# A third tile's output sums in the queries' banks, and earlier turned pieces, at the end of attention

### Which function is being tuned?

```python
q = (_rmsnorm(x @ wq_a.T, q_a_ln_w) @ wq_b.T).reshape(B, S, H, QHD)   # B=4, S=512, H=32, QHD=128
kv = (_rmsnorm(ckv, kv_a_ln_w) @ wkv_b.T).reshape(B, S, H, NOPE + VD)
...
scores = jnp.einsum('bqhd,bkhd->bhqk', q_full, k_full) * softmax_scale
scores = jnp.where(causal[None, None], scores, jnp.finfo(scores.dtype).min)
attn = jax.nn.softmax(scores, axis=-1)
out = jnp.einsum('bhqk,bkhd->bqhd', attn, v).reshape(B, S, H * VD)
return out @ wo.T
```

### Which lines change?

In the last four units (u from 124) a product of tile 2 with kt = 0 to 3 is issued between the scores' first and second parts. The products of tiles 0 and 1 with kt = 0 to 3 are issued in units 128 to 131, before 129 to 132. The fifth weight tile (kt = 4) of all three tiles is issued in unit 132, inside attention's block. The transposed pieces p = 0, 1, 2 of each tile are now issued in units 42 to 54, 74 to 86 and 106 to 118; before, p = 0 was issued in units 123 to 125, p = 1 in units 130 to 132, and p = 2 and 3 in the next block, where only p = 3 is left.

```diff
--- before.py
+++ after.py
@@ -569,7 +569,7 @@
     G = 3
     EARLY = 6
 
-    AHEAD = 4
+    AHEAD = 5
 
     def __init__(self, nc, root, mwd, od, ms):
         def sem(what):
@@ -1915,6 +1915,11 @@
                     e.matmul(ps, qh, kT[1][:, k0:k0 + M], start=False, stop=False)
                     e.matmul(ps, ql, kT[0][:, k0:k0 + M], start=False, stop=False)
                     c += M
+                if part == 0 and u >= NU - 4:
+
+                    w.wait_ge(s_qn, NU)
+                    w.wait_ge(s_qm, NU)
+                    ow.pe_product(e, w, 2, u - NU + 4)
             w.wait_ge(s_hide, 2)
             for part in range(3):
                 n = 3 * u + part
@@ -1951,13 +1956,11 @@
                 qu.pe_query(e, w, x, s_wb)
             if u >= 0 and there(u + 2):
                 turn_q(u + 2)
-            if NU < u <= NU + ow.AHEAD:
+            if NU <= u < NU + ow.AHEAD:
                 w.wait_ge(s_exp, 3 * NU)
                 w.wait_ge(s_bias, 2 * NU)
-                w.wait_ge(s_qn, NU)
-                w.wait_ge(s_qm, NU)
-                for j in range(ow.G):
-                    ow.pe_product(e, w, j, u - NU - 1)
+                for j in range(2 if u < NU + 4 else ow.G):
+                    ow.pe_product(e, w, j, u - NU)
 
     def act(e):
         w = Waits(e)
@@ -2121,13 +2124,12 @@
                 store_o(u - LAG - 2)
             if u == NU // 2:
                 ow.sp_load(e, w, ow.EARLY)
-            if u == NU - 5:
-
-                w.wait_ge(s_ot[0], 16 * 15)
-            if NU - 5 <= u < NU - 5 + ow.G:
-                ow.sp_turn_piece(e, u - NU + 5, 0)
-            if NU + 2 <= u < NU + 2 + ow.G:
-                ow.sp_turn_piece(e, u - NU - 2, 1)
+            for p in range(3):
+                for j in range(ow.G):
+                    if u == 42 + 32 * p + 6 * j:
+
+                        w.wait_ge(s_ot[0], 16 * (4 * p + 3))
+                        ow.sp_turn_piece(e, j, p)
         for kt in range(ow.EARLY + 1, ow.EARLY + 3):
             ow.sp_load(e, w, kt)
 
@@ -2234,12 +2236,10 @@
         loads = iter(range(EARLY + 3, 16))
         for i in range(2):
             w.wait_ge(s_ot[i], 16 * 16)
-        for p in range(2, 4):
-            if p == 3:
-                w.wait_ge(ow.s_o[0], 16 * G)
-            for j in range(G):
-                ow.sp_turn_piece(e, j, p)
-                ow.sp_load(e, w, next(loads))
+        w.wait_ge(ow.s_o[0], 16 * G)
+        for j in range(G):
+            ow.sp_turn_piece(e, j, 3)
+            ow.sp_load(e, w, next(loads))
         for kt in loads:
             ow.sp_load(e, w, kt)
         for t in range(4):
```

### What did one profiled run look like?

How to read it: one execution, slowest core, us unless ns; L and a number is a source line. 1 busy time by engine, 2 the same in 40 slices (tenths; PEclk the granted TensorE clock), 3 DMA queues, 4 the chain that set the end, 5 groups by cost and what they waited for, 6 DMA issues and landing times. The chain is left out here.

```text
span 1613.8 us, 31992 instructions
## 1 busy us (share of the span) xinstructions
PE 1545.7 (96%) x12384; PEld 951.8 (59%) x12384; DVE 1008.0 (62%) x2745; ACT 878.5 (54%) x1665; POOL 811.8 (50%) x706
## 2 busy tenths in 40 slices
PE   5998999999989999999999999899999999999998
PEld 4656555555556777777767777644444444466564
DVE  8898767776778888888888888732110100344433
ACT  7787323323759999999999999931210000211110
POOL 4223345446938888888888888720110000244450
PEclk9999999999999999999999999999999999999999
DMA  9993244545829999999999999997763331233331
GB/s 365 306 333 142 67 102 136 154 131 140 156 70 160 192 181 176 191 181 189 187 179 182 192 174 173 181 224 217 176 165 77 96 84 21 82 66 79 92 79 65
DMA packets 556103, 248.78 MB, mean 154 GB/s; under 512 B 498096, under 2 KB 530992, under 8 KB 555824
## 3 DMA queue, kind: packets, MB, share of 16 engines
q1 hardware_dynamic: 555952, 246.74, 66.4%
HBM read 73.68 MB, written 48.23 MB: 76 GB/s over the span
## 5 line engine op out<-in xcount | busy, mean ns | idle before, releaser
L2078 POOL TENSOR_TENSOR xb<-xb 128x1280 f16<-128x1280 f32 x128 | 335.8, 2623 | 8.2 <-ACT xb L1981 8.1
L1973 ACT ACTIVATE xb<-bk,D_sv,qw_c 128x512 f32<-128x512 f32 (+3 forms) x512 | 289.3, 623 | 4.7 <-DVE D_sv L2036 4.4
L2027 DVE TENSOR_REDUCE bk<-bk 128x1 f32<-128x512 f32 (+3 forms) x512 | 227.5, 490 | 18.1 <-PE bk L1923 17.3
L1981 ACT ACTIVATE xb<-xb 128x1280 f16<-128x1280 f32 x128 | 162.6, 1271 | 15.4 <-DMA xb<-xb 11.7
L92 POOL TENSOR_SCALAR mv<-mv 128x1 f32<-128x1 f32 x64 | 28.2, 440 | 280.1 <-DVE mv L87 279.0
L1914 PE MATMUL bk<-kTh,D_QTh 128*128 128x512 f16 (+3 forms) x512 | 153.7, 300 | 6.4 <-ACT xb L1973 6.3
L1915 PE MATMUL bk<-kTl,D_QTh 128*128 128x512 f16 (+3 forms) x512 | 153.4, 300 | 0.0
L1916 PE MATMUL bk<-kTh,D_QTl 128*128 128x512 f16 (+3 forms) x512 | 146.8, 300 | 0.0
L1938 PE MATMUL D_t<-vh,xb 128*128 128x65 f16 x1280 | 132.2, 194 | 5.6 <-DVE D_on L2046 3.5
L1939 PE MATMUL D_t<-vl,xb 128*128 128x65 f16 x1280 | 132.3, 193 | 0.0
L1940 PE MATMUL D_t<-vh,xb 128*128 128x65 f16 x1280 | 131.7, 194 | 0.0
(11 more groups left out here) (355 smaller groups left out, 4385.1 us busy)
## 6 DMA issues: line engine op xcount, KB each, us to landing
od<-D_os SPq DMA_DIRECT2D x32, 512.0 KB, 3.8
xd<-xb SPq DMA_DIRECT2D x16, 512.0 KB, 4.4
ow_raw<-mwd SPq DMA_DIRECT2D x16, 512.0 KB, 4.7
xb<-xd SPq DMA_DIRECT2D x16, 512.0 KB, 5.9
out_x<-xb SPq DMA_DIRECT2D x16, 512.0 KB, 2.8
xb<-in_x SPq DMA_DIRECT2D x6, 1024.0 KB, 13.2
A_wo<-in_wo SPq DMA_DIRECT2D x6, 1024.0 KB, 7.2
ow_raw<-in_w SPq DMA_DIRECT2D x16, 384.0 KB, 4.6
```

Of the source, the lines that this page charges most:

```text
L1973: m = e.activation(p[:, AT[i]:AT[i] + N], Sb[n % 4][:, c:c + N], ACT.Exp, scale=qw.col(qw.NEG, g), bias=s[:, 7 - i:8 - i])
L1981: e.activation(P2[u % 3][:, 0:1280], P[u % 3][:, :], ACT.Copy).then_inc(s_ph, 1)
L2027: m = e.tensor_reduce(minima(u, i), Sb[n % 4][:, c:c + N], AX.X, ALU.min)
L2078: e.tensor_tensor(P2[u % 3][:, 1280:2560], P[u % 3][:, :], P2[u % 3][:, 0:1280], ALU.subtract).then_inc(s_pl, 1)
```

### How long did it take before?

| what | before |
|---|---|
| time, median of 3 runs | 1612.07 us |
| profiled execution, its own time | 1615.58 us |
| its span | 1613.8 us |
| TensorE (PE) busy over the span | 1545.7 us (96%) |
| VectorE (DVE) busy | 1008.0 us (62%) |
| ScalarE (ACT) busy | 878.5 us (54%) |
| GpSimd (POOL) busy | 811.8 us (50%) |
| mean granted clock of TensorE | 0.993 |
| last scores' matmuls begin (PE timeline) | 1042.18 us |
| first product of the output projection | 1053.56 us |
| last matmul group of the fourth kt | 1072.81 us |
| first matmul of the fifth kt | 1074.07 us |

### Faster or slower?

New time over old: 0.9956, so close to no change.

| what | before | after |
|---|---|---|
| time, median of 6 runs | 1611.24 us | 1604.22 us |
| lowest to highest | 1609.76 to 1614.12 | 1602.86 to 1607.69 |
| profiled execution, its own time | 1615.58 us | 1605.67 us |
| its span | 1613.8 us | 1603.9 us |
| its mean granted clock | 0.993 | 0.997 |

The ratio of the times is 0.9956, with a 95% interval of 0.9945 to 0.9967: the change makes the kernel about 7.1 us faster (5.3 to 8.9). The two profiled executions differ by more, 9.9 us. The profiled one of before lies 4.3 us above its median, so the pair overstates the change.

A forecast was written before the change was run, and what follows sets the result against it. ScalarE was taken to bound attention before 1045 us, nothing full to 1060, then TensorE alone. Gains of 5.2 + 4 + 3.3 - 0.3 = 12.2 us, less about 1 us for disturbance, gave 1601 us, range 1597 to 1606.

The forecast's parts named there:

- The third tile's four products among the last scores: Attention's end: 5.2 us of TensorE products go into existing gaps of about 0.8 us, costing the scores perhaps 0.3 us.
- The wait behind the turned pieces and the idle time ahead of the values: Attention's end: moved pieces end ScalarE's 3.19 us wait, and products a unit sooner fill TensorE's 3.46 us; 4 us recovered.
- The clock: TensorE, 1045 to 1060 us: once fed, its granted clock stays up instead of 0.66, recovering some 3.3 us.
- The disturbance in the middle: Middle of attention: the transposed pieces moved there cost about 1 us, taken off the gain.
- a unit longer than its transposes: Middle of attention: reason to doubt the DMA delay, as a unit with queries lasts longer than the transposes need.
- strongest way to a slower time: Before 1045 us: DMA engines without room, nine pieces delay probabilities by 24 us, kernel ends at 1624 us; slower given 0.02.
- The fifth weight tile inside attention's block: Attention's block border: the tile only moves across it, worth at most the 0.4 us of its barrier.

### Why was the prediction right, and where it missed?

**The main cause.** The kernel is faster because TensorE's idle time and low clock at attention's end are nearly gone. From the first scores of unit 124 to the first product with the seventh weight tile it took 53.66 us before and 42.55 us after, 11.1 us less, and 42.56 or 42.57 us in four other executions with the same order on TensorE. The measured gain is 7.1 us (5.3 to 8.9). Of the 4 us between the two, some 0.3 us on average is the price of the transposed pieces, which now share the DMA queue with the probabilities in the middle of attention, and most seems to lie in the one trace of the kernel before, from an execution slower than most.

**The third tile's four products among the last scores: 5.2 us moved into idle gaps, at a cost of 0.3 us.** The mechanism is right; the cost was under-sized. With these products put back behind the scores and all else of the change kept, the kernel took 1608.2 us, 4.7 us more than the change by the ratios. One product's six matmuls take 1.3 us and the gaps were 0.64 to 1.11 us wide, so three units became 1.06 us longer. The prediction's own figures said as much: four gaps of about 0.8 us hold 3.2 us and not 5.2.

**The wait behind the turned pieces and the idle time ahead of the values: 4 us.** Right. ScalarE's wait of 3.19 us for a DMA at the end is absent after. TensorE's last three idle times ahead of the seventh weight tile were 2.09, 3.46 and 0.45 us; 1.64 and 0.45 are left, 3.9 us less. The steps can be told apart, in this order: the pieces moved alone left waits of 1.65 and 1.50 us and gained 3.8 us at the end; the products a unit sooner then removed the second and gained another 3.1 us (49.85 to 46.71); the third tile among the scores gained the last 4.2 us (46.71 to 42.55).

**The clock: 3.3 us.** Right, a little high. Before, TensorE sat idle 2.09 us and, after 30 short matmuls, 3.46 us more; the mean granted clock from 1045 to 1060 was 0.66, and the first products' three matmuls took 1.26 us in place of 0.65, at 1.2 GHz in place of 2.4 GHz. The same matmuls at either level make the loss 2.9 us: 0.7 and 0.6 us for the two groups of 30 and 1.6 us for the first products. After, with one idle time of 1.64 us, the clock stayed at 1.00. The pieces moved alone left 0.89; with the products a unit sooner as well it was 1.00. "TensorE: Matmul & The Clock Gate" of the Trainium skill, section "What's actually happening", says that a monitor sets the clock by how busy the engine has recently been; the trace agrees: 0.66 in the stretch with the two long gaps, and 1.00 in the one that answers to it.

**The disturbance in the middle: 1 us.** Right on average, but not for the reason that it gave, a unit longer than its transposes. From unit 0's first scores to unit 124's TensorE took 559.9 us in the one trace of before and 558.4, 559.7, 560.2 and 562.6 us in four executions with the pieces placed as in the change, mean 560.2, so 0.3 us more, between 1.5 less and 2.7 more. What the prediction didn't see is that the cost depends on what else the queue issues in the piece's unit. Two of the nine pieces stand right behind a load of the queries' weights and a store of outputs. The first of them held the queue 4.47 us in the first execution, where an ordinary piece took 1.3 us, and ScalarE then waited 4.15 us; in the other three it held it 3.01 to 3.89 us and the longest wait there was 0.98 to 1.52 us. With the same nine pieces moved off both, the middle took 557.6 and 557.9 us, each piece held the queue 1.3 to 1.5 us, and the kernel took 1601.0 us. With six pieces at loads and three together behind a store the middle took 566.4 us and the kernel 1609.2 us. The bytes are the same and the times 8 us apart, so it is the placement that costs, not DMA bandwidth as such. The 4.47 us isn't all the piece's: in the kernel before, with no piece there, a transpose of the probabilities behind the same load and store held the queue 6.57 us in place of some 4.1 us, and beside that the piece added 1.7 us in this pair. How much of the price of a placement is the load, the store or the stacking of pieces was not run apart; a piece behind a store alone held the queue 1.5 to 1.7 us and made no unit of TensorE's longer, while three together there made one 1.5 us longer. The prediction's strongest way to a slower time, 24 us lost to DMA engines with no room, did not come about.

**What stays open.** In all seven traced executions of the changed kernels the end and the middle together gained more against the trace of before than the time did, by 1.3 to 4.7 us, mean 3.6. A lack common to all points to the trace that they share. That execution took 1615.58 us, 4.3 us above its median, and its mean granted clock was 0.993, where 40 later executions of the same kernel had 0.994 to 0.999. Its trace shows some 1.8 us of that excess: about 1.1 us ahead of attention (468.3 us, where the other seven traces have 467.2 on average), and 0.7 us in attention's first unit, which began at the lower clock. To tell where the rest lies, in the middle or at the end, and whether its low clock at the end was longer than in an ordinary execution, would take a second trace of the kernel before, and there is none.

**The fifth weight tile inside attention's block: at most 0.4 us.** Nothing was seen of it: the idle time at the block's border is 0.45 us in both traces.

**The strength of the forecast.** 1601 us was the figure, for a start from 1612.07 us and an 11 us gain; 1604.22 us and 7.1 us were measured, inside the range of 1597 to 1606. The direction and the place of the gain were right. Its size was over by a half and outside the measured interval of 5.3 to 8.9 us. Of that, 1 us is the cost among the scores and the clock, and the rest is most likely that the rows came from an execution above the median.

### What carries over to other kernels?

Before a DMA is moved out of a busy tail, look at what else the same queue issues in the unit that it moves to: a transpose that held the queue 1.3 us alone held it 3.0 to 4.5 us behind one weight load and store and 2.1 to 2.4 us behind another, partly a delay that the next transpose would have had without it, and the best and the worst placement of the same nine transposes were 8 us apart. An idle time of TensorE is worth more than its length when the granted clock falls with it: here idle times of 9.18 us (0.64, 0.64, 0.79, 1.11, 2.09, 3.46 and 0.45) fell to 2.09 us, 7.1 us less, and the stretch became 11.1 us shorter, of which the clock was 2.9 us. Compare the profiled execution with the median before summing its rows, because its excess is not a gain to be had, and measure a stretch from one instruction to another instead of adding up waits of an engine that others may absorb: ScalarE's waits in the middle grew by 2 us on average, TensorE's time there by 0.3 us.

### What did the runs show of the hardware that was not expected?

- A small transpose of 1.3 us held the DMA queue 3.01 to 4.47 us in four executions when issued right behind one weight load and a store, 2.12 to 2.43 us behind another such pair, and 1.52 to 1.71 us behind a store alone.
- TensorE's granted clock was 0.89 over 15 us with two idle times of 1.65 and 1.50 us shortly apart, and 1.00 with the first of them alone.
- The stretch from unit 124 to the seventh weight tile repeats to 0.02 us in five executions (42.55 to 42.57 us), and from there to the end of the span all eight traces take 531.9 to 532.0 us. The stretch ahead of attention, the same work in all, took 465.7 to 471.4 us; the longest has a mean granted clock of 0.98 from 0 to 200 and from 400 us on, and the second execution of the change, at 466.2 us, has 1.00 throughout.
